# Splitting the key stacking by batch, packing the router by column groups, and a last attention block with its own tail

## The diff under test

- Keys are stacked by batch: batch 0 first, then the queries of block 0, then batch 1 around the staged maxima. The first scores wait for batch 0 only, those of block 1 for batch 1.
- The value products of batch 1 move from ahead of the first scores to between and behind them. For the last 26 context rows each head's rows go to a 32-row column group of the array and 128 columns are computed instead of 512; their scale is found later in block 0.
- The router uses four column groups, one for each 128 of the 512 features, in place of an accumulation; a product with a folded identity adds and transposes the four.
- The two extra rounds of slots go. The last block has a tail of its own: four output banks for its projection, and norm, transpose, router and store tile by tile. The softmax of scores moves there, 28 of 32 tiles before the last block's rows are ready, and 4 behind them.

The diff, cut to its core:

```diff
--- before.py
+++ after.py
...
-        context_values = ((pw[:, :], po[:, 0]), (po[:, 1], po[:, 0]))
+        context_values = ((pw[:, :], po[:, 0]), (pw[:, :], pw[:, :]))
...
+        last_out, last_rows = (pw[:, :], pb[:, 0], pb[:, 1], pl[:, 0]), (ptr[:, :], pl[:, 1], po[:, 0], po[:, 1])
...
-            def stack_keys():
+            def stack_keys(b, parts):
                 sp.wait_ge(stacks_ready, 1)
                 sp.wait_ge(kc_hi_done, 2)
-                for part, z in enumerate((0, 0, 1)):
+                for part in parts:
+                    z = part // 2
                     if z == 1:
                         sp.wait_ge(kc_lo_done, DC)
-                    for b in range(B):
-                        for j in range(HC):
-                            heads, at = kc[j * DH:(j + 1) * DH, z, b, :, :], slice(part * DH, (part + 1) * DH)
-                            sp.dma_start(by_chunk(ks[:, b, :, :])[at, :, j, :], heads[:, :, 0:P]).then_inc(s_keys, 16)
-                            sp.dma_start(by_chunk(kr[:, b, :, :])[at, :, j, 0:KR], heads[:, :, P:KV]).then_inc(s_keys, 16)
+                    for j in range(HC):
+                        heads, at = kc[j * DH:(j + 1) * DH, z, b, :, :], slice(part * DH, (part + 1) * DH)
+                        sp.dma_start(by_chunk(ks[:, b, :, :])[at, :, j, :], heads[:, :, 0:P]).then_inc(s_keys[b], 16)
+                        sp.dma_start(by_chunk(kr[:, b, :, :])[at, :, j, 0:KR], heads[:, :, P:KV]).then_inc(s_keys[b], 16)
...
             load_rows(0)
             load(1)
-            stack_keys()
+            stack_keys(0, (0, 1, 2))
             stack_queries(0)
+            stack_keys(1, (0,))
+            load(2)
             stack_maxima(0)
-            load(2)
+            stack_keys(1, (1, 2))
             stack_queries(1)
...
+                if exists(g - 1) and g < BLKS:
                     store_normed(g - 1)
                 if exists(g + 2):
                     stack_queries(g + 2)
             load_scans(2)
+            for t in range(TT):
+                sp.wait_ge(xn2_ready, LAST * TT + t + 1)
+                sp.dma_start(rows(xn2_d, LAST)[:, t, :], xn2[:, t, :]).then_inc(s_xn2st, 16)
             for k in range(2):
                 sp.wait_ge(s_x1st[k], 16 * (BLKS // 2))
-            sp.wait_ge(s_xn2st, 16 * BLKS)
+            sp.wait_ge(s_xn2st, 16 * (LAST + TT))
...
+            for t in range(TT):
+                pool.wait_ge(mv2_ready, LAST + t + 1)
+                order.mark(pool.tensor_tensor(ve[:, 1, t:t + 1], mv[:, 1, t, 1:2], eps[:, 0:1], ALU.add))
+                order.settled()
+                pool.tensor_tensor(rstd[:, 1, t:t + 1], ve[:, 1, t:t + 1], neghalf[:, 0:1], ALU.pow).then_inc(rstd2_ready, 1)
...
+            def last_rows_out(t):
+                act.wait_ge(x_full, LAST * TT + t + 1)
+                act.activation(x2t[:, :, t * P:(t + 1) * P], last_rows[t].rearrange("p (c n) -> p c n", c=DC),
+                               ACT.Copy).then_inc(x_free, 1)
...
             maxima(0)
             for t in range(TT):
                 queries_high(1, t)
-            context_values_out(1, 0)
             act.wait_ge(esc_ready, 1)
             for s in range(NL):
-                if s == HC:
-                    context_values_out(1, 1)
                 weights(0, 0, s)
-            for g in range(BLKS + 1):
+            context_values_out(1, 0)
+            for g in range(BLKS):
                 for i in range(SLOTS_OF_BLOCK):
...
+            values_high(LAST, DC - 1)
+            exp_of(0)
+            for n in range(len(SCAN_AT), len(SCAN_AT) + 8):
+                scan_first(n)
+            last_rows_out(0)
+            for n in range(len(SCAN_AT) + 8, len(SCAN_AT) + 10):
+                scan_first(n)
+            last_rows_out(1)
+            last_router_rows(0)
+            last_rows_out(2)
+            last_router_rows(1)
+            last_rows_out(3)
+            last_router_rows(2)
+            last_router_rows(3)
+            exp_of(1)
...
+            dve.memset(rw[:, :, :], 0.0).then_inc(rw_pad_ready, 1)
+            dve.memset(rb[:, :], 0.0).then_inc(rw_pad_ready, 1)
...
+            dve.tensor_reduce(fold[:, :], ident[:, :].rearrange("p (c n) -> p n c", c=DC)[:, 0:E, :], AX.X, ALU.add)\
+               .then_inc(fold_ready, 1)
...
                 maximum(0, n)
             stage_maxima(0)
-            context_values_low(0)
             for t in range(TT):
                 queries_low(1, t)
-            values_abs_max(1, 0)
...
+                    if g == 0 and i == 0:
+                        values_abs_max(1, 0)
                     if g == 0 and i == 2:
+                        values_abs_max(1, 1)
+                    if g == 0 and i == 4:
                         scale_power(2)
-                    if g == 0 and i == 4:
+                    if g == 0 and i == 6:
                         scale_out(2)
                     if g == 0 and i in RESIDUAL_AT:
...
+            def scores_of(n):
+                tiles = SCORED[n]
+                dve.wait_ge(exp_done, n + 1)
+                order.mark(dve.tensor_reduce(lsum[:, tiles], exp_rows[:, tiles, :], AX.X, ALU.add))
+                order.settled()
+                order.mark(dve.reciprocal(lsum[:, tiles], lsum[:, tiles]))
+                order.settled()
+                order.mark(dve.tensor_tensor(scores[:, :, tiles].rearrange("p e t -> p t e"), exp_rows[:, tiles, :],
+                                             lsum[:, tiles].unsqueeze(2).broadcast_to([P, tiles.stop - tiles.start, E]),
+                                             ALU.mult))
+            def last_residual(t):
+                dve.wait_ge(xb_ready, LAST * TT + t + 1)
+                dve.wait_ge(w_full, LAST * TT + t + 1)
+                dve.scalar_tensor_tensor(xr[:, LAST % 2, t, :], last_out[t], tgs[:, LAST % B, 1:2], xr[:, LAST % 2, t, :],
+                                         ALU.mult, ALU.add).then_inc(w_free, 1)
+                dve.wait_ge(w_free, LAST * TT + t + 1)
+                order.mark(dve.bn_stats(stats[:, 1, t, :], xr[:, LAST % 2, t, :]))
+                order.settled()
...
+            def last_norm(t):
+                dve.wait_ge(rstd2_ready, LAST + t + 1)
+                at_least(dve, s_xn2st, 16 * LAST)
+                dve.wait_ge(x_full, LAST * TT)
+                dve.tensor_scalar(xn2[:, t, :], xr[:, LAST % 2, t, :], mv[:, 1, t, 0:1], rstd[:, 1, t:t + 1],
+                                  ALU.subtract, ALU.mult).then_inc(xn2_ready, 1)
+            values(LAST, DC - 1, 1)
+            router(LAST - 1)
+            values_low(LAST, DC - 1)
+            dve.wait_ge(p_lo, BLKS * SLOTS_OF_BLOCK)
+            order.settled()
+            dve.wait_ge(r_free, LAST)
+            shift_logits(0, logits[:, SCORED[0], :])
+            last_residual(0)
+            scores_of(0)
+            last_residual(1)
+            last_norm(0)
+            last_residual(2)
+            last_norm(1)
+            last_residual(3)
+            last_norm(2)
+            last_norm(3)
+            dve.wait_ge(r_full_T, LAST + TT)
+            shift_logits(1, ptr[:, 0:TT * E].rearrange("p (t e) -> p t e", e=E))
+            scores_of(1)
...
             def context_values_of(b, z, k):
                 out = context_values[b][z]
-                pe.matmul(out, ct[:, b, k, z * P:(z + 1) * P], wkv[:, k, :, 1, :], start=k == 0, stop=False)
+                if z == 0:
+                    pe.matmul(out, ct[:, b, k, 0:P], wkv[:, k, :, 1, :], start=k == 0, stop=False)
+                    if k == DC - 1:
+                        pe.matmul(out, ones[:, :], b_kv[:, 1, :], start=False, stop=True).then_inc(kv_full, 1)
+                    return
+                for j in range(HC):
+                    pe.matmul(out[j * DH:(j + 1) * DH, 0:P], ct[:, b, k, P + j * DH:P + (j + 1) * DH],
+                              wkv[:, k, :, 1, :].rearrange("p (c j) d -> p j c d", j=HC)[:, j], start=k == 0, stop=False)
                 if k == DC - 1:
-                    pe.matmul(out, ones[:, :], b_kv[:, 1, :], start=False, stop=True).then_inc(kv_full, 1)
+                    for j in range(HC):
+                        done = pe.matmul(out[j * DH:(j + 1) * DH, 0:P], ones[:, 0:DH],
+                                         b_kv[:, 1, :].rearrange("p (c j d) -> p j c d", j=HC, d=DH)[:, j], start=False, stop=True)
+                    done.then_inc(kv_full, 1)
             def logits_of(g, c, s):
...
+                    if g == 1:
+                        pe.wait_ge(s_keys[1], KEYS_STACKED)
...
                 done.then_inc(x_full, 1)
-            def router(g, c):
-
-                if c == 0:
-                    pe.wait_ge(x_free, (g + 1) * TT)
-                done = pe.matmul(pw[0:E, :], rw[:, c, :], x2t[:, c, :], start=c == 0, stop=c == DC - 1)
-                if c == DC - 1:
-                    done.then_inc(r_full, 1)
+            def router(g):
+                pe.wait_ge(x_free, (g + 1) * TT)
```

(143 more changed lines are left out.)

39 lines of the change are left out of this document (23 added, 16 removed).

## What the kernel has to compute

```python
# B=2, S=2048, D=512; context 154 rows per batch; 16 heads of 32; E=8 experts, 1024 tokens per expert
x = x + tanh(g_xattn) * xattn(layernorm(x), ctx, W_kv, b_kv, W_o, b_o)
def ffn(xn):                               # xn = layernorm(x)
    logits = xn @ router_w + router_b      # 4096 x 8
    scores = softmax(logits, axis=-1)
    G, idx = top_k(scores.T, 1024)         # per expert
    h1 = relu(xn[idx] @ w1 + b1)
    return scatter_add(idx, (h1 @ w2 + b2) * G)
x = x + tanh(g_ffn) * ffn(layernorm(x))
```

## Where the time went without the edit

| quantity | value |
|---|---|
| time before, median of 3 runs | 1877.0 us (1875.63 to 1878.7) |
| time of the profiled execution | 1877.45 us |
| span of its profile | 1875.7 us |
| TensorE busy | 1733.5 us (92%) |
| VectorE busy | 1299.9 us (69%) |
| ScalarE busy | 1145.3 us (61%) |
| mean granted TensorE clock | 0.966 of full speed |
| stretch 0 to 60 us: TensorE busy, clock | 41.15 us, 0.82 |
| stretch 60 to 80 us | 11.56 us, 0.51 |
| stretch 80 to 110 us | 24.39 us, 0.78 |
| stretch 194 to 238 us (one attention block) | 36.69 us, 1.00 |
| stretch 467 to 490 us (tail of the last block) | 15.43 us, 0.91 |
| stores of 1 MB (`out_rows`, `normed_rows`), issue to landing | 4.3 us, 4.5 us |
| load of 512 KB (`weights_scanned`), issue to landing | 4.0 us |

### Profiler output for the unedited kernel

One profiled execution on the slowest core, in us unless ns is written; L12 is line 12 of the kernel. 1 busy time (PEld: TensorE's weight loads), 2 busy tenths in 40 slices (PEclk: granted clock), 3 DMA queues, 4 the chain that ended last, 5 costly groups with the idle time before them and its releaser, 6 DMA issues.

```text
span 1875.7 us, 28638 instructions
## 1 busy us (share of the span) xinstructions
PE 1733.5 (92%) x10519; PEld 870.7 (46%) x10520; DVE 1299.9 (69%) x2150; ACT 1145.3 (61%) x1740; POOL 768.0 (41%) x675
## 2 busy tenths in 40 slices
PE   7678888888687999999999999999999999999998
PEld 4245444444373444444444444444444444444443
DVE  4688877854477877768767676867767686675760
ACT  2276666666315874686587478558747856864650
POOL 2166666665213344345243343524424443442312
PEclk8769999998899999999999999999999999999999
DMA  4343334343403554463453455436346544624103
GB/s 163 69 110 98 120 120 125 98 136 136 159 19 101 181 178 102 113 185 94 122 184 114 101 145 176 113 90 190 97 124 168 152 112 95 198 55 120 50 1 45
DMA packets 126053, 223.17 MB, mean 119 GB/s; under 512 B 16555, under 2 KB 61995, under 8 KB 125919
## 3 DMA queue, kind: packets, MB, share of 16 engines
q1 hardware_dynamic: 111582, 187.82, 32.4%
q0 software_dynamic: 14336, 33.56, 9.4%
HBM read 174.00 MB, written 33.55 MB: 111 GB/s over the span
## 4 chain that ended last, share of the span: by engine, by line
PE 66%; DVE 4%; ACT 2%; issue 1%; POOL 1%; DMA 0%; POOLq 0%; ACTq 0%; DVEq 0%
PE p_results L2266 11%; PE p_results L2268 11%; PE p_results L2267 11%; PE p_products L2248 10%; PE p_products L2251 10%; PE p_products L2250 10%; PE p_tokens_T L2228 1%; ACT hidden_hi L1629 1%; ACT hidden L1629 1%; ACT weights_scanned L128 0%; PE p_tokens_T L2187 0%; DVE carried L1831 0%; PE p_tokens_T L2212 0%; ACT down_weights_hi L1604 0%; DVE onehot_p L1914 0%
## 5 line engine op out<-in xcount | busy, mean ns | idle before, releaser
L2266 PE MATMUL p_results<-down_weights_hi,hidden_hi 128*128 128x512 f16 x1024 | 388.1, 379 | 1.0 <-DVE hidden_lo L1978 1.0
L2268 PE MATMUL p_results<-down_weights_hi,hidden_lo 128*128 128x512 f16 x1024 | 388.1, 379 | 0.0
L2267 PE MATMUL p_results<-down_weights_lo,hidden_hi 128*128 128x512 f16 x1024 | 388.1, 379 | 0.0
L1629 ACT ACTIVATE hidden_hi<-hidden,b_scaled,relu_scale 128x512 f16<-128x512 f32 x256 | 206.7, 807 | 256.5 <-DVE hidden L1955 197.0
L2248 PE MATMUL p_products<-token_blocks_hi,up_blocks_hi 128*128 128x512 f16 x896 | 340.6, 380 | 11.3 <-DVE token_blocks_lo L2044 4.2
L2251 PE MATMUL p_products<-token_blocks_hi,up_blocks_lo 128*128 128x512 f16 x896 | 340.6, 380 | 0.0
L2250 PE MATMUL p_products<-token_blocks_lo,up_blocks_hi 128*128 128x512 f16 x896 | 340.6, 380 | 0.0
L1978 DVE TENSOR_TENSOR hidden_lo<-hidden,hidden_hi 128x512 f16<-128x512 f32 x256 | 211.7, 827 | 90.3 <-ACT hidden L1629 89.3
L465 POOL TENSOR_TENSOR probs<-exps,probs 128x512 f16<-128x512 f32 x160 | 188.9, 1185 | 137.7 <-ACT probs L508 136.0
L1504 POOL DMA_INDIRECT out_rows<-results,index_scatter x64 | 114.3, 1786 | 228.3 <-ACT results L1660 182.6
L1629 ACT ACTIVATE hidden<-hidden,b_scaled,relu_scale 128x512 f32<-128x512 f32 x256 | 204.8, 800 | 0.0
(11 more groups left out here) (326 smaller groups left out, 3254.3 us busy)
## 6 DMA issues: line engine op xcount, KB each, us to landing
weights_raw<-in_w SPq DMA_DIRECT2D x128, 512.0 KB, 5.0
weights_scanned<-in_w SPq DMA_DIRECT2D x118, 512.0 KB, 4.0
x_in<-in_x SPq DMA_DIRECT2D x8, 1024.0 KB, 5.3
x_rows<-in_x SPq DMA_DIRECT2D x8, 1024.0 KB, 6.0
q_stack<-q_hi SPq DMA_DIRECT2D x64, 128.0 KB, 2.7
out_rows<-x_rows SPq DMA_DIRECT2D x8, 1024.0 KB, 4.3
normed_rows<-x_normed SPq DMA_DIRECT2D x8, 1024.0 KB, 4.5
q_stack<-q_lo SPq DMA_DIRECT2D x32, 128.0 KB, 2.9
```

What stands on the lines that cost most here:

```text
L1629: done = act.activation(rows_of, hid[:, k, :], ACT.Relu, scale=relu_scale[:, bass.ds(e, 1)], bias=b1s[:, bass.ds(e * FC + chunk, 1)])
L2266: pe.matmul(py[:, t, :], high[:, tok], w2h[:, at, :], start=begin, stop=False)
L2267: pe.matmul(py[:, t, :], high[:, tok], w2l[:, at, :], start=False, stop=False)
L2268: done = pe.matmul(py[:, t, :], low[:, tok], w2h[:, at, :], start=False, stop=end)
```

## A guess before measuring

It took the experts' matrix work, filling TensorE from about 560 us on, as untouched, so every microsecond attention ends earlier comes off the end: 10 + 5 + 7 = 22 us, giving 1855 us, range 1845 to 1866.

## On the chip

The kernel now needs 1.4% less time.

The changed kernel takes 1850.7 us (median of 4 runs, 1847.8 to 1854.4) against 1876.9 us: a ratio of 0.9861, 95% interval 0.9841 to 0.9881, or 26.2 us less. The profiled execution took 1849.63 us, with a span of 1847.9 us against 1875.7. TensorE is busy 1711.2 us instead of 1733.5, VectorE 1298.7 instead of 1299.9, and the mean granted clock is 0.964 instead of 0.966.

The account below looks back on a forecast made before the run.

Parts of the forecast that it names:

- Start: Start of the kernel: first scores near 71 us instead of 82.39, 11 us less about 1, so 10 us.
- the value work that returns later: Value products taken from ahead of the first scores return inside block 0, costing about 1 us of the 11.
- a lower clock: Part of the strongest way to slower: the denser start lowers the granted clock, eating all gains; 1882 us, slower 0.03.
- Router: Router in seven blocks: 1.2 us less on TensorE in each, 8 in all, of which about 5 reach the end.
- Packed float32 products might not overlap: Router's column groups, part of the strongest way to slower: packed float32 products don't overlap; 1882 us, slower 0.03.
- Tail: After the last block: three waits of 0.91 us go, norm, router and softmax overlap the projection; end near 489, 7 us.
- Softmax moved ahead: In the tail: most of the softmax, before in series up to 495.62 us, overlaps the projection; within the tail's 7 us.
- Experts block: Experts' matrix work, filling TensorE from about 560 us on, is left alone; attention's earlier end should come off the end.

## Review

### Why the prediction was right

The time came out as forecast, 26 us less where 22 were predicted, but two of its three terms were wrong in size, one too small and one too large, and offset each other. That the sum came so near is partly luck.

The main cause is the router in column groups. Put alone into the old kernel it took 14.7 us off (1877.1 to 1862.4 us), and taken out of the changed one it cost 13.7 us (1850.7 to 1864.4 us). The second is the order of the queue at the start: with all keys stacked first again the changed kernel took 1859.5 us, 8.8 more, of which up to 3 us can come from a load of 1 MB that then stood right ahead of the row maxima. The new tail brought nothing that can be measured: with the old tail kept, the kernel took 1847.5 us.

- **Start, forecast 10 us: right in size.** The prediction halved the 31.1 us of key stacking, let the chain of row maxima set the first scores near 71 us, and took 1 us off for the value work that returns later. The first scores ran at 69.49 us, 12.9 earlier, but 4.2 of that was gone by the fifth tile, and 8.7 to 9.0 us stayed. The loss is not the returning work, which runs behind the fifth tile. It is for the most part the clock: from 60 to 80 us TensorE was granted 0.51 of full speed before and 0.50 after (1.2 GHz), the earlier tiles now fall into that stretch, and three of the four products between them took 1.7 to 2.1 us instead of 1.02, 2.6 us in all. The prediction named a lower clock as a danger and gave it no term in the sum.
- **Router, forecast 5 us: the term that was mis-sized, twice.** First, it read one row of four records, 1.88 us, as the whole router of a block. A float32 product of 512 columns makes two records here, so the four products are eight records, in two slots, 3.5 us together; packed they take 1.0. The saving is 2.0 us a block after the dearer fold, not 1.2. Second, it cut the saving from 8 to 5 us because TensorE idles for 6 to 7 us of a block of 44; no reading gave that rate, and a block takes 47.6 us, with 7.7 idle. Nearly all of that idle time is waits for results of VectorE that come after TensorE's own earlier work; 7.4 us of it stayed after the change (1.9 and 1.5 us for the two largest, before and after), so work taken from between the waits shortened the block in full, 47.6 to 45.1 us.
- **Packed float32 products might not overlap: they did.** Eight records went from 3.5 to 1.0 us, 3.5 times less. The Trainium skill, "TensorE: Matmul & The Clock Gate", section "Why this matters for your kernels", says that small products of few output rows run at the same time when each lands in a column group of its own, and gives 2.38 times for three of 512 columns. This trace, with four in float32, agrees that they overlap.
- **Tail, forecast 7 us: wrong.** The mechanism was seen (stores of 2 MB and two weight loads queued within some 3 us, and a wait for them) but both of its sizes were too small: from the last transposes of values it allowed 19.3 us of engine work (466.73 to 486) and 3 us of waiting, and the new tail took 23.2 and 4.2. From these transposes to the experts block the traces show 29.4 us before, 27.4 with the new tail, and 26.3 and 27.5 in the two runs with the old tail and the packed router. So what the tail gained is the last block's router, 5.34 us of TensorE before and partly at half clock. The overlap that the new tail adds saved 2.8 us of engine time (23.2 us against 26.0 in the faster of these two) and gave 4.2 back waiting for its stores; its projection began 1.5 us late and at half clock. With the last two weight loads issued behind those stores the queue's wait fell from 5.9 to 1.3 us, so it is the traffic ahead of them. The Trainium skill, "DMA: Bandwidth & Descriptors", section "Two DMAs through the same engine are not ordered", says that within one queue of a transfer engine descriptors start in order and are pipelined. Stores of 256 KB that took 6.8 us to land behind 2 MB and 4.4 us behind 1 MB are in line with that.
- **Softmax moved ahead: worth little.** It was 3 us at the head of the experts block, but that block's own constants and loads held VectorE until 4.1 to 4.3 us after its first instruction in every kernel looked at. From that instruction to the first product of an expert it takes 73.8 and 74.2 us in the two runs that keep the softmax there, and 73.3 to 73.6 in the five traces with it moved, about half a microsecond less. The kernel before took 74.9, with a lower clock.
- **Experts block, left out of the forecast.** It was 2.9 us shorter in the first pair of traces (1379.6 to 1376.7 us). Most of that is spread between executions: the same experts code took 1376.7 to 1378.3 us in the five traces with the softmax moved, and 1378.4 and 1379.2 in the two runs that keep it. The granted clock over the last 50 us ahead of the first products was 0.93 before and 0.97 after, but also 0.97 in a run with the old head, so the change is not shown to be its cause.

### What to carry to other kernels

Count all records of an operation in one round of the loop before pricing it: one row of the timeline was half of this router. On an engine that runs a fixed order of work, idle time made of waits for its own earlier results is no cushion, and what is taken from between such waits comes off in full. Before a tail is split finer, look at what ends last there: here it was a store behind other traffic, and reordering two loads cut that wait more than the overlap saved.

### Not expected of the hardware

Two neighbouring blocks lose 2.5 and 0.8 us where the granted clock falls for some ten microseconds, and executions of the same program differ in it. The profiled execution of the changed kernel ran 254 to 299 us at 1.00 (2.4 GHz). The one with two weight loads moved, which is the same program up to some 460 us, had 0.58 from 294 to 304, mostly the lower level of 1.2 GHz; the one with the value product moved back had 0.59 there, and the one with the packed router alone 0.58 from 304 to 314, at the same place of its block. In the 10 us ahead of it TensorE was busy 8.4 us in each of these, and as long in the execution that kept its clock. So three of the six traces with the packed router in every block show this stretch, and it can't be put down to any one edit. The runs of the changed kernel spread over 6.6 us, those of the kernel before over 3.1. That such stretches cause the wider spread was not tested.
